# Third pass of a graph network: picks of one unit and slot sums of the unit before, alternated bucket by bucket on TensorE

### What is the reference?

```python
# third pass (second layer), h = relu(layernorm(x))
m_in = concatenate([h[src], edge_emb_W[edge_type]], axis=-1)
m    = relu(m_in @ msg_W.T + msg_b)          # one message per edge
agg  = segment_sum(m, dst) / clip(deg, 1)
out  = agg @ upd_W.T + upd_b
y    = layernorm(h + out) * ln_g + ln_b      # then added to x
```

### What was edited?

The picks of unit n and the slot sums of unit n-1 are issued in one loop over buckets. Three buckets of picks come first; from the fourth on, each pick (if one is left) is followed by one slot sum (if one is left). The waits that stood before the slot sums now stand before the first of them, behind the fourth pick. The semaphore unit_picked is raised by the last pick as before, and unit_summed by the last sum. The last unit's sums, after the pass, are still done by summed_unit.

```diff
+    AHEAD = 3
...
-                def picked_unit(c, u, n):
-
+                def picked_and_summed(c, u, n):
+
+                    m = len(UNITS[u])
+                    sums = len(UNITS[(n - 1) % U]) if n > 0 else 0
+                    ahead = AHEAD
                     pe.wait_ge(src_hot_ready, n + 1)
                     if n >= 2:
                         pe.wait_ge(message_rests, n - 1)
-                    for j in range(len(UNITS[u])):
-                        last = pick(c, u, j)
-                    last.then_inc(unit_picked, 1)
+                    for j in range(max(m, sums + ahead)):
+                        if j < m:
+                            picked = pick(c, u, j)
+                            if j == m - 1:
+                                picked.then_inc(unit_picked, 1)
+                        if ahead <= j < sums + ahead:
+                            if j == ahead:
+                                slots_of(n - 1)
+                            summed_slot = slot_sum(n - 1, j - ahead)
+                            if j == sums + ahead - 1:
+                                summed_slot.then_inc(unit_summed, 1)
+
+                def slots_of(n):
+
+                    pe.wait_ge(dst_wide_ready, n + 1)
+                    pe.wait_ge(message_rests, n + 1)
+                    if n % U == 0 and n > 0:
+                        pe.wait_ge(block_added, OFF[2] + n // U)
...
                         if layer == 2:
-                            picked_unit(c, u, b * U + u)
-                            if b * U + u > 0:
-                                summed_unit(b * U + u - 1)
+                            picked_and_summed(c, u, b * U + u)
```

### Where does the old version spend its time?

The page is one execution under the profiler, slowest core; times in us unless marked ns, Lnnn a source line. Parts: engine busy times, 40 slices in busy tenths (PEclk is TensorE's granted clock), DMA queues, the critical chain, the costliest instruction groups (busy, mean ns, idle before and its releaser), DMA issues.

```text
span 1602.5 us, 38157 instructions
## 1 busy us (share of the span) xinstructions
PE 1420.3 (89%) x14875; PEld 1203.7 (75%) x14875; DVE 1183.1 (74%) x2523; ACT 736.7 (46%) x915; POOL 1139.0 (71%) x1106
## 2 busy tenths in 40 slices
PE   0289999999999997799999999769999999899993
PEld 0178888989889887455555556669999899898993
DVE  6899999999999974012333433468899999899895
ACT  5434444444444445000101211257777777767773
POOL 3787777777877634777777777367777777877771
PEclk9999999999999998899999999879999999999997
DMA  5444555455455545888888998656666666655661
GB/s 143 135 142 161 168 165 176 163 172 181 152 179 167 167 163 183 240 275 247 254 247 248 284 280 241 219 149 177 187 177 180 181 188 179 176 172 175 171 167 51
DMA packets 180954, 299.69 MB, mean 187 GB/s; under 512 B 28256, under 2 KB 127154, under 8 KB 180770
## 3 DMA queue, kind: packets, MB, share of 16 engines
q1 hardware_dynamic: 141858, 217.42, 42.0%
q0 software_dynamic: 38912, 79.75, 19.0%
HBM read 215.68 MB, written 81.35 MB: 185 GB/s over the span
## 4 chain that ended last, share of the span: by engine, by line
PE 39%; POOL 24%; DVE 16%; issue 13%; DMA 4%; ACT 2%; DVEq 1%; SPq 0%; POOLq 0%
PE banks L1294 38%; POOL rows_all L950 23%; DVE region_b L1779 2%; DMA rows_all<-table,src_all 2%; DVE region_a L1779 1%; DMA region_a<-near_tab 1%; DVE dst_slots L1779 1%; DVE message_rest L2358 1%; DVE rows_all L2395 1%; DVE src_hot L1779 1%; POOL region_b L970 1%; DVE hot L1779 1%; DVE region_b L1811 1%; ACT message_top L1261 1%; DVE agg L2294 1%
## 5 line engine op out<-in xcount | busy, mean ns | idle before, releaser
L950 POOL DMA_INDIRECT rows_all<-table,src_all x928 | 1057.4, 1139 | 351.1 <-issue 293.2
L1294 PE MATMUL banks<-region_a,htab 128*128 128x256 bf16 (+1 forms) x4128 | 636.8, 305 | 6.5 <-issue 4.9
L1294 PEld LDWEIGHTS banks<-region_a,htab 128*128 128x128 bf16 (+1 forms) x4128 | 404.6, 99 | 172.8 <-issue 10.6
L1237 ACT ACTIVATE region_a<-banks 128x1024 bf16<-128x1024 f32 (+2 forms) x272 | 234.9, 864 | 301.4 <-PE banks L1294 301.4
L2294 DVE TENSOR_TENSOR agg<-agg,banks 128x128 f32 (+1 forms) x165 | 53.1, 322 | 261.9 <-PE banks L1294 192.9
L1294 PE MATMUL banks<-dst_wide,message_top 128*128 128x256 f32 x780 | 201.7, 296 | 35.9 <-DVE message_rest L2358 27.9
L1294 PE MATMUL banks<-hot,rows_all 128*128 128x128 bf16 (+1 forms) x2432 | 198.5, 238 | 12.2 <-DMA rows_all<-table,src_all 12.1
L1294 PE MATMUL banks<-type_rows,region_b 128*128 128x128 bf16 x1132 | 199.2, 221 | 7.0 <-DVE region_b L2210 7.0
L1258 ACT ACTIVATE dst_wide<-dst_slots 128x1792 fp32r<-128x1792 bf16 (+1 forms) x120 | 190.1, 1585 | 33.1 <-PE banks L1294 18.7
L1294 PEld LDWEIGHTS banks<-hot,rows_all 128*128 128x128 bf16 (+1 forms) x2432 | 188.5, 127 | 21.0 <-issue 15.8
L1294 PE MATMUL banks<-dst_wide,message_rest 128*128 128x256 f32 x780 | 191.9, 283 | 0.0
(11 more groups left out here) (235 smaller groups left out, 1722.8 us busy)
## 6 DMA issues: line engine op xcount, KB each, us to landing
region_a<-near_tab SPq DMA_DIRECT2D x100, 384.0 KB, 4.4
near_tab<-region_a SPq DMA_DIRECT2D x68, 448.0 KB
near_tab<-region_a SPq DMA_DIRECT2D x68, 384.0 KB
region_a<-near_tab SPq DMA_DIRECT2D x32, 512.0 KB, 6.1
rows_all<-table,src_all POOLq DMA_INDIRECT x928
src_in_all<-src_tab SPq DMA_DIRECT2D x60, 224.0 KB
region_b<-type_tab SPq DMA_DIRECT2D x60, 224.0 KB
src_in_all<-src_tab SPq DMA_DIRECT2D x60, 192.0 KB
```

Of the source, the lines that this page charges most:

```text
L950: nc.gpsimd.indirect_dma_start(out=to[:, c, :], out_offset=None, in_=tab[layer], in_offset=bass.IndirectOffsetOnAxis(ap=cols[:, c:c + 1], ...
L1237: nc.scalar.activation(near[slot][:, at:at + own, :], near_ps[h][:, 0:own, :], ACT.Copy)\
L1294: return nc.tensor.matmul(to, left, right, start=start, stop=stop)
```

### What were the times without the change?

| | |
|---|---|
| Time, median of 3 runs | 1605.37 us (1603.49 to 1611.07) |
| The profiled execution: its own time, its span | 1604.25 us, 1602.5 us |
| TensorE matmuls busy (PE), weight loads (PEld) | 1420.3 us (89%), 1203.7 us (75%) |
| VectorE (DVE), ScalarE (ACT), GpSimd (POOL) busy | 1183.1 us (74%), 736.7 us (46%), 1139.0 us (71%) |
| picks by message rows (banks<-htab,src_hot) | 2340 matmuls, mean 220 ns |
| slot sums, the two halves (message_top, message_rest) | 780 and 780 matmuls, mean 296 and 283 ns |
| message_top on ScalarE, message_rest on VectorE | 120 each, mean 858 and 1018 ns |

### Faster or slower?

Change in run time: +2.0%.

| | before | after |
|---|---|---|
| Time, median of 8 runs each | 1605.5 us | 1638.77 us (1636.36 to 1642.42) |
| Ratio to before | | 1.0203, interval 1.0185 to 1.0222 |
| Profiled execution, span | 1602.5 us | 1636.8 us |
| First slot sum to last slot sum | 1062.3 to 1571.9 us | 1062.0 to 1606.4 us |

The kernel became 2% slower, and the loss lies inside the third pass: up to its first slot sum the two traces are within 0.4 us, and the stretch from there to the last sum grew from 509.5 to 544.4 us, by 34.9.

What follows compares the result with a forecast made beforehand. The prediction took TensorE to bound the third pass, with VectorE close behind. It added 24 us for weight changes and 14 us for lost slack to 1605 us, giving 1643 us, range 1614 to 1670.

Steps and rivals of the forecast that it cites:

- TensorE bounds the pass, and nothing is taken away: Third pass: TensorE busy 93 to 97% at clock 1.00; the same matmuls run, so only their order can change the time.
- A change of weights costs 0.08 us, 300 more are 24 us: TensorE, first sum after a pick: four-byte weight load behind a 128-column matmul costs 0.08 us, 300 more times, 24 us.
- the way back to the picks: TensorE, going from a slot sum back to picks: claimed to cost nothing visible.
- Lost slack, 7 to 35 us, taken as 14: Last pick to first sum: TensorE cover 3.0 to 2.0 us, chain 2.2; some 70 units at 0.1 to 0.5 us each.
- Adding the two: Whole kernel: 1605 us plus 24 for weight changes plus 14 for lost slack gives 1643 us.
- The way to the other side: Ahead of the first sum: semaphore waits cause the 0.08 us, mixed loads hide; about 1600 us, no chance of its own given.

### Why was the prediction right in sum, and where its terms were off?

The cause first. The reordered third pass runs 2.0% longer (1605.5 to 1638.8 us) for two reasons of about equal size. Alternating picks with slot sums makes TensorE pay for a four-byte weight load that it can't hide 297 more times, at 0.058 us, 17.2 us; and the later last pick with the earlier wait makes it stand 15.7 us longer for message_rest. Each was shown alone: with all picks of a unit ahead of the sums of the unit before it again, and the alternation moved to those sums and the first three picks of the unit after it, the kernel took 1615.9 us, 10 above before; with two-byte operands in the slot sums, where a change from picks to sums costs nothing, the alternated order was still 21.6 us slower than the old one (1628.7 against 1607.1), and its waits were 21.7 us longer. That the price is one of the weight load, and not of the change of type, shows where four-byte matmuls follow bf16 ones of 256 columns, in the kernels with two-byte slot sums: the steps there are 0.109 and 0.112 us, as without a change.

**TensorE bounds the pass, and nothing is taken away.** Right. The number of instructions is the same, the granted clock 1.00 before and after, and the loss lies between the first and the last slot sum (509.5 to 544.4 us). TensorE isn't far ahead of the others, though: when it was given time back, a part of it turned into waiting, as the adding of the two below shows.

**A change of weights costs 0.08 us, 300 more are 24 us.** The mechanism was right, the size too large: this is the term that was mis-sized. The 0.08 was read as 0.20 us between the two halves of the first sum less the usual 0.12. But that first half starts only 0.03 us after the last pick's matmul, where picks follow each other at 0.055 us, so 0.03 us of the 0.20 are the pick's own. Counted from the last pick to the second half, which spans the whole disturbance, the price is 0.058 us, and 297 of them make 17.2 us. In the alternated stretch a bucket takes 0.53 us against 0.457 apart, so up to 0.07 with the way back to the picks, which had been put at nothing. Doubling the number of added changes, with the waits left in place, gave 1660.6 us, another 22 (18.9 in the pass of the traces). The count of changes, 300, was right. In the Trainium skill, the page "TensorE: Matmul & The Clock Gate", section "Weight-path perf modes — Fast Weight Load (FWL) and DoubleRow", says that the fast weight load is on for 128 weights whose type isn't FP32. The traces agree: a load of 128x128 lasts 98 ns at the median in bf16, and 188 to 192 ns in the four-byte tiles.

**Lost slack, 7 to 35 us, taken as 14.** The mechanism was right: TensorE's work between last pick and first sum was said to shrink from 3.0 to 2.0 us against a chain of 2.2 (message_top on ScalarE, then message_rest on VectorE), and where nothing else stood between, it shrank from 3.10 to 1.95 (medians) against a chain that takes 2.3 when nothing holds it up. TensorE's waits ahead of the slot sums, counted from the starts of the matmuls, grew by 15.7 us, but that 14 came so near is in part luck. It stood for some 70 units without a window sum. The growth lies almost all in the 43 of them that have no type rows between either (32.5 to 46.5 us, about 0.33 us each); in the 32 with type rows it was 3.7 to 4.0, and with a window sum between it stayed below 1 us. The loss of 1.15 us of cover cost less than a third of that per unit, as the chain itself became shorter (3.4 to 2.8 us, medians) and 12 of the 43 units had not waited before. That the last pick comes later fits what ScalarE shows: it waited 144.5 us for picks from 1080 to 1600 us, where it waited 73.3 before.

**Adding the two.** The sum (1643) came 4 us too high: the changes were put 7 us too high, the waits 2 us too low, and some 2 us of the pass are in neither. Adding is not quite exact. With the waits where the change put them but only two changes per unit in place of 3.5, the pass became 6.3 us shorter, not 10.3, as waits took some of the gain; the whole time fell by only 2 to 3 us, which the intervals don't separate from zero. So the split into 17 and 16 us is that of the trace, and what the removal of one of them would bring is less sharp: giving the slack back while keeping most of the changes brought 23 us (1638.8 to 1615.9).

**The way to the other side: the 0.08 us belongs to the semaphore waits and doesn't multiply.** Refuted. It was there in every alternated bucket, with no wait ahead of it, and it vanished with bf16 operands in the sums while all the semaphore waits stayed where they were (0.11 us from half to half, 0.44 us for a bucket).

### What carries over to other kernels?

Before two kinds of matmul are alternated on TensorE, look at which weight load then stands behind which matmul: here a long load (four-byte, 188 ns) behind a short matmul (128 columns) was paid for at every change, and the price is read from the matmul before the change to the second one behind it. Then look at what the order did for other engines: a block of independent matmuls between a result and its use is cover for the ScalarE and VectorE work in between. Alternation that delays the result and advances the use takes that cover from both ends, and here it cost only in the units where little else stood between: 43 of 119.

### What did the runs show of the hardware that was not expected?

- A 128x128 weight load of a four-byte tile lasts 188 to 192 ns in the profile and one of bf16 98 ns. Behind a 256-column matmul neither slows the sums much (a start every 0.117 us and every 0.109 us), while behind a 128-column matmul, at 0.0555 us from start to start, only the four-byte one shows: 0.058 us. Behind a 256-column bf16 matmul a four-byte load doesn't show either (0.109 us to the matmul behind it, 0.112 to the next).
- The start of a matmul in the trace lies before the end of its weight load, and behind a pick by more than elsewhere: 1304.30 for a load that runs from 1304.27 for 0.19 us. The lost time then shows as a longer matmul (0.36 instead of 0.28 us) and not as idle time, so TensorE's busy time rose from 1420.3 to 1440.8 us, and its share hardly moved (89 to 88%), while the kernel lost 2%.
- Storing message_top, message_rest and dst_wide as bf16 in the old order changed nothing in the time (ratio 1.0002). The sums became shorter (0.218 instead of 0.235 us a bucket), but the waits ahead of them went up from 36.1 to 54.6 us.
